# Graph attention on eight cores: the order of work up to the first values, two more tiles masked by a product, the second maximum, and the tiny term

**Profile.** One profiled execution on the slowest core, in us unless ns is written; L12 is line 12 of the kernel. 1 busy time (PEld: TensorE's weight loads), 2 busy tenths in 40 slices (PEclk: granted clock), 3 DMA queues, 4 the chain that ended last, 5 costly groups with the idle time before them and its releaser, 6 DMA issues.

```text
span 71.3 us, 1631 instructions; the slowest of 8 cores (69.6 to 71.3 us)
## 1 busy us (share of the span) xinstructions
PE 59.8 (84%) x559; PEld 40.6 (57%) x559; DVE 58.7 (82%) x140; ACT 51.9 (73%) x133; POOL 47.3 (66%) x63
## 2 busy tenths in 40 slices
PE   0079999995998699979994899999999999999800
PEld 0033544533674486658663577686777866799700
DVE  0075859989999999999999969599989999996550
ACT  5139479867799799995962699949799999972000
POOL 5803947488956099999997999999963999100000
PEclk9999999999999999999999999999999999999999
DMA  0979999899999999999820000000000000000022
GB/s 8 274 189 289 389 285 182 269 326 402 386 315 345 345 345 352 303 343 326 310 78 0 0 5 0 0 9 0 0 0 0 0 0 9 0 0 0 5 75 72
DMA packets 3464, 11.11 MB, mean 156 GB/s; under 512 B 384, under 2 KB 640, under 8 KB 3456
## 3 DMA queue, kind: packets, MB, share of 16 engines
q1 hardware_dynamic: 3456, 11.01, 47.7%
HBM read 10.75 MB, written 0.26 MB: 154 GB/s over the span
## 4 chain that ended last, share of the span: by engine, by line
PE 59%; DVE 24%; issue 7%; DMA 4%; ACT 1%; DVEq 1%
PE scores L599 7%; PE sums L632 7%; PE scores L652 7%; PE sums L633 7%; PE sums L630 7%; DVE w_lo L469 7%; PE scores L602 7%; PE scores L605 7%; DVE scores L462 5%; DVE v L432 5%; DMA x_sb<-x 4%; PE scores L609 3%; PE turned L641 3%; DVE squares_y L410 2%; DVE yt_lo L428 2%
## 5 line engine op out<-in xcount | busy, mean ns | idle before, releaser
L630 PE MATMUL sums<-v,w_hi 128*128 128x129 f16 x128 | 23.4, 220 | 0.8 <-DVE v L432 0.8
L632 PE MATMUL sums<-v,w_hi 128*128 128x128 f16 x128 | 23.4, 222 | 0.0
L633 PE MATMUL sums<-v,w_lo 128*128 128x129 f16 x128 | 23.4, 218 | 0.0
L351 ACT ACTIVATE w_hi<-scores 128x512 f16<-128x512 f32 x32 | 19.1, 597 | 4.5 <-DVE scores L462 4.3
L469 DVE SCALAR_TENSOR_TENSOR w_lo<-scores,w_hi 128x512 f16<-128x512 f32 x32 | 21.7, 680 | 0.5
L340 ACT ACTIVATE scores<-scores 128x512 f32<-128x512 f32 x32 | 19.0, 597 | 0.0
L599 PE MATMUL scores<-xt_hi,yt_hi 128*128 128x512 f16 x32 | 12.2, 380 | 2.8 <-DVE w_lo L469 2.6
L630 PEld LDWEIGHTS sums<-v,w_hi 128*128 128x128 f16 x128 | 12.4, 96 | 3.7 <-issue 1.2
L632 PEld LDWEIGHTS sums<-v,w_hi 128*128 128x128 f16 x128 | 12.4, 97 | 2.6
L633 PEld LDWEIGHTS sums<-v,w_lo 128*128 128x128 f16 x128 | 12.7, 99 | 0.0
L605 PE MATMUL scores<-xt_hi,yt_lo 128*128 128x512 f16 x32 | 12.1, 379 | 0.0
(11 more groups left out here) (80 smaller groups left out, 81.4 us busy)
## 6 DMA issues: line engine op xcount, KB each, us to landing
adj<-adj_t SPq DMA_DIRECT2D x16, 512.0 KB, 17.5
y_sb<-y SPq DMA_DIRECT2D x3, 512.0 KB, 11.0
y_sb<-y SPq DMA_DIRECT2D x2, 256.0 KB, 4.2
x_sb<-x SPq DMA_DIRECT2D x1, 256.0 KB, 3.1
out<-result SPq DMA_DIRECT2D x2, 128.0 KB, 2.0
```

What stands on the lines that cost most here:

```text
L351: act.activation(w_hi[:, t % W_SLOTS, :], weights_of(t), ACT.Copy, scale=PSCALE).then_inc(hi_ready, 1)
L630: pe.matmul(bank[:, o:o + ACC_W], hi, high, start=(t == 0 and j % PER_BANK == 0), stop=False, skip_group_check=True)
L632: pe.matmul(bank[:, o:o + D], hi, low, start=False, stop=False, skip_group_check=True)
L633: return pe.matmul(bank[:, o:o + ACC_W], lo, high, start=False, stop=(t == MT - 1), skip_group_check=True)
```

**Starting point.**

- median of 3 runs: 72.93 us (72.79 to 73.04)
- the profiled execution: 73.06 us, span of the slowest core 71.3 us
- spans of the cores: 69.6 to 71.3 us, granted TensorE clock 0.988 to 1.000
- busy in the span: PE / DVE / ACT / POOL: 84% / 82% / 73% / 66%
- longest waits of TensorE for VectorE (scores behind w_lo): 2.6 us in 4 waits
- loads: 11.0 MB, DMA engines busy until about 36 us

**Reference program.**

```python
# per core: 512 rows of x (4096 x 128) and of adj (4096 x 4096 of 0 and 1), all of y (4096 x 128)
EPS, NEG = 1e-08, -1e10
h = jnp.maximum(_layernorm(x), 0.0)                     # eps 1e-05
cos = _l2norm(h) @ _l2norm(y).T                         # _l2norm(v) = v / max(|v|, EPS)
P = softmax(cos + (1.0 - adj) * NEG, axis=-1)
out = x + 0.5 * (P @ y) + 0.5 * h
```

**Modification.**

- **Loads:** the adjacency loads 2 and 3 go ahead of y's fourth chunk, loads 4 and 5 ahead of its fifth.
- **First maximum:** tiles 8 to 15 get one floor, and the reduction reads the floored norms. The diagonal is made by ScalarE, between exp(0) and exp(1). TensorE spreads it before turn(1). On VectorE mask(1) and w_lo(0) go ahead of y_lo(1), w_lo(1) ahead of mask(2); on ScalarE w_hi(0) goes ahead of y_hi(1), and exp(2) behind the first v_hi. Two warm products go.
- **Walls:** tiles 6 and 7 join WALL_TILES; GpSimd makes their absences behind to_unit(2), and takes three of the following ones earlier. Floors and powers go in fewer, larger groups; late squares in groups of two or three tiles from s = 6 on; v_lo of tiles 4 to 7 one step later.
- **Second maximum:** one step earlier on VectorE (s = 12), diagonal on ScalarE at s = 13, and y_max at s = 14 now behind w_lo(12).
- **Tiny term:** one product into `turned` ahead of tile 29's values, copied by ScalarE behind its last w_hi, and added to both banks by VectorE between the values of tiles 30 and 31.

The diff, without the hunks that only declare the semaphores and the old `add_tiny`:

```diff
--- before.py
+++ after.py
@@ -44,20 +44,21 @@
 ACT_TILES = (0, 1, 2, 3, 4, 5, 8, 9, 10, 11) + tuple(range(EARLY_TILES, MT, 2))
 DVE_TILES = tuple(t for t in range(MT) if t not in ACT_TILES)
 
-FLOOR_GROUPS = ((0, 4), (4, 8), (8, 12), (12, 16), (16, 20), (20, 24), (24, 28), (28, 32))
+FLOOR_GROUPS = ((0, 4), (4, 8), (8, 16), (16, 20), (20, 24), (24, 32))
 SCALE_GROUPS = ((0, 2), (2, 4)) + FLOOR_GROUPS[1:]
 HALF = BATCH // 2
 
-WALL_TILES = (8, 9, 10, 11, 12, 14, 15, 17, 18, 20, 22, 24, 26, 28, 30)
+WALL_TILES = (6, 7, 8, 9, 10, 11, 12, 14, 15, 17, 18, 20, 22, 24, 26, 28, 30)
 WALL = 2.0 ** 36
 LAG = 1
 
-LATE_SQUARES = {4: (16, 18), 5: (18, 20), 6: (20, 22), 7: (22, 24), 8: (24, 26), 9: (26, 28), 10: (28, 30),
-                11: (30, 32)}
-FLOOR_STEPS = {6: 4, 8: 5, 10: 6, 12: 7}
-BOUND_STEP = 13
+LATE_SQUARES = {6: (16, 19), 7: (19, 21), 8: (21, 24), 9: (24, 26), 10: (26, 29), 11: (29, 32)}
+FLOOR_STEPS = {7: 3, 9: 4, 12: 5}
+BOUND_STEP = 12
+BOUND_TURN = 5
 
 DEV_STEPS = (22, 23)
+
 
 
 def build(nc, x, y, adj_t, out):
@@ -191,11 +195,13 @@
             load_y(2)
             load_adj(0)
             load_adj(1)
-            load_y(3)
             load_adj(2)
             load_adj(3)
+            load_y(3)
+            load_adj(4)
+            load_adj(5)
             load_y(4)
-            for k in range(4, MT // ADJ_STEPS):
+            for k in range(6, MT // ADJ_STEPS):
                 load_adj(k)
             for i in range(NT // PER_BANK):
                 tiles = slice(i * PER_BANK, (i + 1) * PER_BANK)
@@ -262,27 +268,27 @@
             scale(0)
             y_scales(3)
             to_unit(2)
-            y_scales(4)
+            absences(6)
+            absences(7)
             to_unit(3)
             absences(8)
             absences(9)
             absences(10)
+            absences(11)
+            y_scales(4)
+            to_unit(4)
+            absences(12)
             y_scales(5)
-            to_unit(4)
-            absences(11)
-            absences(12)
-            y_scales(6)
             to_unit(5)
-            fold(0)
             absences(14)
             absences(15)
-            y_scales(7)
-            to_unit(6)
+            fold(0)
             absences(17)
             fold(1)
+            y_scales(6)
+            to_unit(6)
             absences(18)
             scale(1)
-            y_scales(8)
             absences(20)
             fold(2)
             to_unit(7)
@@ -376,13 +382,20 @@
                 act.copy(yt_hi[:, cols], first_turned[i][:, 0:BW // 2]).then_inc(y_hi_done, 1)
                 y_squares(4 + 4 * i, 8 + 4 * i)
 
+            def y_diagonal(step):
+
+                act.wait_ge(ymax_reduced, step + 1)
+                act.activation(ymax_diag[:], ident[:], ACT.Copy, scale=ymax_p[:, 0:1]).then_inc(ymax_diagonal, 1)
+
             exp_scores(0)
+            act.wait_ge(consts_ready, 6)
+            y_diagonal(0)
             exp_scores(1)
-            exp_scores(2)
+            weights_hi(0)
             y_hi(1)
-            weights_hi(0)
             act.wait_ge(y_scale_done, 1)
             v_hi(0, 1)
+            exp_scores(2)
             weights_hi(1)
             v_hi(1, BATCH)
             for t in range(LAG + 2, MT):
@@ -391,6 +404,8 @@
                 weights_hi(t - LAG)
                 if s in LATE_SQUARES:
                     y_squares(*LATE_SQUARES[s])
+                if s == BOUND_STEP + 1:
+                    y_diagonal(1)
                 if s in DEV_STEPS:
                     deviations(NT - 2 + DEV_STEPS.index(s))
                 if s % BATCH == 0 and s // BATCH + 1 < BATCHES:
@@ -401,6 +416,8 @@
                     v_hi(s - 1, s - 1 + BATCH)
             for t in range(MT - LAG, MT):
                 weights_hi(t)
+            act.wait_ge(total_spread, 1)
+            act.copy(tiny_row[:], turned[:, 0:ACC_W]).then_inc(tiny_row_done, 1)
 
         @block.vector
         def _(dve):
@@ -432,13 +449,10 @@
                 dve.scalar_tensor_tensor(v[:, t0:t1, D + 1:VW], y_sb[:, t0:t1, :], scale_of(t0), v[:, t0:t1, 0:D],
                                          ALU.mult, ALU.subtract).then_inc(v_ready, 1)
 
-            def y_bound(t1, step):
-
-                squares_done(t1)
-                dve.tensor_reduce(ymax_p[:], sumsq_y[:, 0:t1], AX.X, ALU.max).then_inc(ymax_step, 1)
-                dve.wait_ge(ymax_step, 2 * step + 1)
-                dve.tensor_scalar(ymax_diag[:], ident[:], ymax_p[:, 0:1], Y_FLOOR, ALU.mult,
-                                  ALU.max).then_inc(ymax_step, 1)
+            def y_bound(t1):
+
+                dve.wait_ge(y_floored, [f1 >= t1 for _, f1 in FLOOR_GROUPS].index(True) + 1)
+                dve.tensor_reduce(ymax_p[:], floored_y[:, 0:t1], AX.X, ALU.max).then_inc(ymax_reduced, 1)
 
             def y_max(bank, step):
                 dve.wait_ge(ymax_spread, step + 1)
@@ -452,6 +466,17 @@
                     dve.wait_ge(summed, EARLY_TILES)
                 row_sums = sums[i][:, 0:PER_BANK * ACC_W].rearrange("p (j w) -> p j w", w=ACC_W)[:, :, 0:D]
                 dve.tensor_scalar(row_sums, row_sums, scale_ratio[:, 0:1], None, ALU.mult).then_inc(rescaled, 1)
+
+            def add_tiny(i):
+
+                dve.wait_ge(tiny_row_done, 1)
+                if i == 0:
+                    dve.wait_ge(summed_late, 1)
+                else:
+                    dve.wait_ge(summed, MT - 1)
+                row_sums = sums[i][:, 0:PER_BANK * ACC_W].rearrange("p (j w) -> p j w", w=ACC_W)
+                dve.tensor_tensor(row_sums, row_sums, tiny_row[:].unsqueeze(1).to_broadcast([P, PER_BANK, ACC_W]),
+                                  ALU.add).then_inc(tiny_added, 1)
 
             def mask(t):
                 if t in WALL_TILES:
@@ -509,31 +534,30 @@
             y_squares(8, 14)
             first_lo(1)
             y_squares(14, 16)
-            y_bound(EARLY_TILES, 0)
             y_floor(2)
+            y_bound(EARLY_TILES)
             mask(0)
             y_max(sums[0], 0)
+            mask(1)
+            weights_lo(0)
             y_lo(1)
-            weights_lo(0)
-            mask(1)
             v_lo(0, 1, 1)
-            y_floor(3)
+            weights_lo(1)
             mask(2)
-            weights_lo(1)
             v_lo(1, BATCH, 2)
             for t in range(LAG + 2, MT):
                 s = t - LAG + 2
                 mask(t)
-                if s == BOUND_STEP + 1:
+                weights_lo(t - LAG)
+                if s == BOUND_STEP + 2:
                     y_max(turned, 1)
-                weights_lo(t - LAG)
                 if s in LATE_SQUARES:
                     y_squares(*LATE_SQUARES[s])
                 if s in FLOOR_STEPS:
                     y_floor(FLOOR_STEPS[s])
                 if s == BOUND_STEP:
-                    y_bound(MT, 1)
-                if s == BOUND_STEP + 2:
+                    y_bound(MT)
+                if s == BOUND_STEP + 4:
                     dve.wait_ge(y_scale_done, 2)
                     dve.reciprocal(y_rscale[:], y_scale[:]).then_inc(y_rscale_done, 1)
                     dve.wait_ge(y_rscale_done, 1)
@@ -551,10 +575,14 @@
                 b = s // BATCH + 1
                 if s % BATCH == 0 and b < BATCHES:
                     y_lo(b)
-                if s % BATCH == 1:
+                if s % BATCH == 1 and s > BATCH + 1:
                     v_lo(s - 1, s - 1 + BATCH, s // BATCH + 2)
+                if s == BATCH + 2:
+                    v_lo(BATCH, 2 * BATCH, 3)
             for t in range(MT - LAG, MT):
                 weights_lo(t)
+            add_tiny(0)
+            add_tiny(1)
 
             dve.wait_ge(residual_done, 1)
             dve.wait_ge(out_scale_done, 1)
...
 
@@ -674,22 +698,26 @@
             score(1)
             score(2)
             keep_warm(scores[3], 3)
+
+            pe.wait_ge(ymax_diagonal, 1)
+            pe.matmul(sums[0][:, 0:P], ones[:], ymax_diag[:], start=True, stop=True).then_inc(ymax_spread, 1)
             turn(1)
-
-            pe.wait_ge(ymax_step, 2)
-            pe.matmul(sums[0][:, 0:P], ones[:], ymax_diag[:], start=True, stop=True).then_inc(ymax_spread, 1)
             score(3)
             keep_warm(scores[4], 3)
             score(4)
-            keep_warm(turned, 2)
             for t in range(MT):
                 if 0 < t < MT - AHEAD:
                     score(t + AHEAD)
                 b = t // BATCH + 2
-                if t % BATCH == 0 and 2 < b < BATCHES:
-                    if t == BOUND_STEP - 1:
-                        pe.wait_ge(ymax_done, 2)
+                if t % BATCH == 0 and 2 < b < BATCHES and b != BOUND_TURN:
                     turn(b)
+                if t == BOUND_STEP:
+                    pe.wait_ge(ymax_done, 2)
+                    turn(BOUND_TURN)
+                if t == MT - 3:
+                    pe.wait_ge(total_done, 1)
+                    pe.wait_ge(y_split, BATCHES + 1)
```

(25 more changed lines are left out.)

8 lines of the change are left out of this document (4 added, 4 removed).

**After the run.** The kernel now needs 3.6% less time.

The changed kernel takes **70.41 us** (median of 4 runs; the three undisturbed ones 70.04 to 70.49, their median 70.34) where the kernel before took 72.89 beside it (72.79 to 73.04, 4 runs): ratio 0.9642, 95% interval 0.9597 to 0.9686. The fourth run, 75.77, had one die at a lower TensorE clock and is left out of the ratio. The forecast was 70.9 (69.9 to 72.4). The profiled execution took 70.49, its span is 68.7 us, core 0 is the slowest.

A forecast was written before the change was run, and what follows sets the result against it. TensorE was taken to wait for VectorE up to tile 12's products and to rule after that. From the 72.93 us median, 2.3 gained up to there and 0.27 lost at the end gave 70.9, range 69.9 to 72.4.

The forecast's parts named there:

- Two regimes: Whole kernel: TensorE waits for VectorE until tile 12's value products (40.84 us), then runs without a gap.
- The lock: VectorE's operations on SBUF alone wait for GpSimd's present instruction to end; PSUM readers do not, GpSimd's pow is excepted.
- pow: Rival, chance 0.07: GpSimd's pow also holds up v_lo(0), values start at 17.3, the front gives nothing: 71.2 us.
- The front: Up to the first values: maximum some 0.2 us later, v_lo(0) not blocked, values start at 17.04, 0.29 earlier.
- the walk: Row durations carried through all five queues from 17 to 40 us, giving tile 12's products at 38.5 instead of 40.84.
- Tiles 6 and 7: New walls: two masks (1.2 us) leave VectorE, TensorE gets +0.43, GpSimd gets two absences of 0.62.
- the stall: Ahead of tile 12's products: TensorE waits 0.16 at score(8) and some 0.6 at score(17).
- folds in the way: Rival, chance 0.25: last square and floor before tile 12 wait for folds, its products start at 39.6: 72.0 us.
- The 2.3 us are kept: After tile 12: TensorE's work is the same and GpSimd has a lead to spend, so the 2.3 us gain stays.
- 2.1 us behind: Sign at the end: the first inverse comes 2.1 us behind tile 30's first product.
- that is worth nothing: At the end: dropping the second half's two tiny sums gains nothing, as VectorE's closing chain starts from the first bank.
- no stall left: Rival, chance 0.09: VectorE's SBUF operations all fall between GpSimd's, tile 12's products at 37.8: 70.1 us.

The follow-up runs named there:

- folds small: Changed kernel with each of GpSimd's eight folds cut to one number per partition instead of 512: 69.99 us, ratio 0.9566.
- folds late: Changed kernel with GpSimd's fold(0) and fold(1) moved behind the absence of tile 20: 70.18 us, ratio 0.9597.
- front undone: Changed kernel with the old order up to the first values on all engines, new grouping of floors and powers kept: 70.48 us, ratio 0.962.
- maximum first: Changed kernel with the maximum over bare norms plus a floor-value column, the floor of eight numbers behind mask(0): 69.89 us, ratio 0.956.
- walls undone: Changed kernel with tiles 6 and 7 masked by VectorE again, without their absences and fourth products: 72.06 us, ratio 0.9859.
- shifted kernel: Kernel before the change with four tiny fills added at the start of VectorE's program: 73.08 us, ratio 0.9973.
- combination 1: Changed kernel with tiny term undone, both maxima ahead of their floors, all folds two by two behind absences 22, 24, 26, 28: 70.53 us, ratio 0.9633.
- loads undone: Changed kernel with the old load order, y's last chunks ahead of the adjacency loads: 71.18 us, ratio 0.9727.

**Why the prediction came out as it did, point by point.**

**What bounds.** Two regimes, split at tile 12's products, are borne out. TensorE's own work up to there was to be 20.25 + 0.43, that is 20.68; folds small, without a wait, crosses it in 20.65. Tile 12's products start at 38.25 for a forecast of 38.5.

**The lock.** Right for the floor (ends at 13.37, forecast 13.3) and for the places by the folds; folds late and folds small test it directly. As a rule for all of VectorE's operations on SBUF alone it was too wide: the reduction at 12.30 in the kernel before took 0.17 beside unit_y, and from that row the cheaper order of the maximum first could have been had. The rival "pow" (0.07) fell: v_lo(0) at 16.41 ran at its usual speed in the midst of the pow. The Trainium skill ("SBUF — State Buffer", "Who interferes with whom") has whoever starts first hold the pair of SBUF ports that the two engines share for the whole instruction; by it v_lo(0) would have lasted to 16.94, and the trace has 16.76. For a fold and a unit row the trace agrees with that rule (the floor lasts to 33.35 where the fold ends at 33.31, and to 13.37 where unit_y ends at 13.35).

**The front: this step missed, in its cause more than in its size.** I wrote 0.29, "what gains is the rest", meaning the new order of the masks. Measured are 0.21, and front undone shows that the new front without the grouping lost 0.25. The gain was an effect that I had priced but booked to the wrong edit: v_lo(0) no longer meets unit_y(2). The same effect came with the old order. And the floor ahead of the maximum, which I had in the walk at its full length without asking what it costs, was the dear part: 0.85, against the 0.60 that the rest of the new front brings. That the sum for the front came near was luck.

**Tiles 6 and 7.** The price (+0.43) is right, the return was underestimated: undone, they cost 2.0 us up to tile 12, of which two masks are 1.2. With the absences in between, VectorE also waits less for GpSimd (2.0 us against 4.0). The walk carried each of these operations by itself, so the sum did not suffer from it. The loads came in time for absence(6), and with the old order they came within 0.54 too; what the new order brings in time is the load of tiles 8 and 9.

**Tile 0 to 12.** Forecast 21.46 (38.5 - 17.04), measured 21.05. The term that was mis-sized is the stall: 0.16 + 0.6 by the sum, 0.40 in the trace (21.05 - 20.65). Score(8) did not wait, and score(17) started at 36.94 for 37.08 in the walk, with an idle figure of 0.22. A tenth was an error of adding up: rows 3 have 1.31 from score(17) to tile 12's products (39.53 to 40.84), so a w_lo(12) seen at 37.08 gives 38.39 and not 38.5. The rival "folds in the way" (0.25) did not come about, but the maximum first and walls undone, with floors of 1.21, show how near it was.

**The second half and the end.** "The 2.3 us are kept" holds: tile 12 to 30 takes 0.17 more (6.30 + 17.89 for 6.21 + 17.81). That is the sum of three things: the tiny product at tile 29 adds 0.28 (17.89 for 17.61 undone), the folds add 0.09 up to tile 16, and 0.20 of the kernel before is gone (17.81 for 17.61), most of it a short wait ahead of the score at 52.35, which starts 0.22 behind the value product before it instead of 0.057. "After that it runs without a gap" passed over that wait. The end was to lose 0.27; the tiny term costs 0.26. The first inverse follows tile 30's first product by 1.83; the sign "2.1 us behind" counted in the 0.25 that stands ahead of tile 29, and without it the forecast was 1.88. But two of its parts were misread. I took 66.33 as the last product of the first bank and 0.38 as the hand-over; 66.33 belongs to tile 30's second bank. The first bank's last product started at 65.98, and the rest was the hand-over (0.33 to 0.36 us between TensorE's last start and VectorE, as 63.93 to 64.29) and the delay that the shifted kernel takes away. And "that is worth nothing", said of the second bank's tiny sums, is only true with that delay: without it the closing chain does wait for the second bank. The two errors hide each other, since the delay (0.37) and the wait for the second bank (0.36) are alike long. That was luck too.

**The whole.** Forecast 70.9, measured 70.41. By the table's steps the front gained 0.08 less than forecast, tile 0 to 12 gained 0.45 more (2.50 for 2.05), and from tile 12 on 0.13 less was lost (0.14 for 0.27): 0.50 in all. The time is nearer to the 70.1 of the rival "no stall left" than to the forecast, but a stall of 0.40 was left, half of what I had.

**What to carry to other kernels.**

Where operations of one engine wait for the other's running instruction, as VectorE's did here for GpSimd's, their cost is set by what the other runs at that moment: list the short operations on the one and the long ones on the other side by side, and move the long ones that nobody waits for (here sums for the end) to where the first engine has idle time. Every gain shifts the phases, so the placing is to be done again behind each step: the same folds cost 0.3 us more once VectorE came 0.85 earlier, and combination 1 lost 1.2 by folds in a wrong place. And before an edit is credited with a gain, undo it alone: the new front lost 0.25 us, which the grouping of the powers had covered, and inside it one edit lost 0.85 and the rest gained 0.60.

**What the runs showed of the hardware that I had not expected.**

- **pow on GpSimd doesn't hold up VectorE, but VectorE holds up pow.** The pow of eight numbers takes 1.65 us at 15.29 with v_lo(0) beside it unhindered (0.35). At 35.10, behind a v_lo that runs from 34.68 to 35.68, the same pow takes 2.09. Why the one waits and the other does not was not measured.
- **One number can cost as much as 512.** scale_ratio, 128x1, took 1.18 us, to the end of the fold it waited for; its shortest time in these runs is 0.16.
- **Four instructions at the start can take away 0.37 us at the end.** The kernel before loses it ahead of its first closing instruction on all eight cores, and with four fills more it is gone on all eight. That it hangs on the instruction's place in the program is the likely reading; what the engine does in that time stays open.
- **Loads that are nearly in time show on a few cores.** The loads undone cost two cores 1.9 us and five cores nothing; the slowest core's trace alone would read as a general loss, a typical core's as none.
